# Attention scores from unsplit fp32 queries and keys, four 32-row products in four row groups

**Trace summary.** How to read it: one execution, slowest core, us unless ns; L and a number is a source line. 1 busy time by engine, 2 the same in 40 slices (tenths; PEclk the granted TensorE clock), 3 DMA queues, 4 the chain that set the end, 5 groups by cost and what they waited for, 6 DMA issues and landing times. The chain is left out here.

```text
span 4500.3 us, 90179 instructions
## 1 busy us (share of the span) xinstructions
PE 4079.4 (91%) x35796; PEld 3243.5 (72%) x35860; DVE 2895.8 (64%) x3724; ACT 2269.0 (50%) x3292; POOL 2228.7 (50%) x940
## 2 busy tenths in 40 slices
PE   3996999999999999999999876999999799699967
PEld 2775777777777777777777655877878677577753
DVE  3564788888888888888888655343342344344436
ACT  1111788888888888878888523222222211031113
POOL 0111888988988888898898302222222011102105
PEclk7998999999999999999999997999999899899978
DMA  3878999999999899989988443010000300110031
GB/s 115 299 277 267 347 339 330 335 331 328 347 335 338 310 332 327 348 316 334 342 316 313 165 140 116 19 37 20 19 19 10 110 19 19 54 66 26 22 107 75
DMA packets 314731, 896.74 MB, mean 199 GB/s; under 512 B 40388, under 2 KB 139716, under 8 KB 244868
## 3 DMA queue, kind: packets, MB, share of 16 engines
q1 hardware_dynamic: 300772, 849.95, 53.8%
q0 software_dynamic: 11808, 43.91, 2.7%
q10 hardware_dynamic: 1920, 0.01, 0.0%
HBM read 776.31 MB, written 109.05 MB: 197 GB/s over the span
## 5 line engine op out<-in xcount | busy, mean ns | idle before, releaser
L671 POOL TENSOR_TENSOR scores<-scores,mask 128x2048 f32<-128x2048 f32 x448 | 1827.7, 4120 | 291.3 <-DMA scores<-in_fside_Bx16xSxS 291.2
L772 DVE CUSTOM_DVE_ANT_0 scores<-ps_s,scores 128x2048 f32<-128x2048 f32 x512 | 1173.4, 2292 | 270.4 <-PE ps_s L686 141.9
L696 PE MATMUL ps_t<-ident,scores 128*128 128x128 f32 x8192 | 1119.4, 280 | 1.9 <-DVE probsT L779 1.8
L696 PEld LDWEIGHTS ps_t<-ident,scores 128*128 128x128 f32 x8192 | 886.0, 141 | 242.1 <-DVE probsT L779 128.5
L798 ACT ACTIVATE scores<-scores,neg_top 128x2048 f32<-128x2048 f32 x512 | 1026.5, 2005 | 42.7 <-DVE neg_top L772 33.2
L779 DVE COPY probsT<-ps_t 128x512 f32<-128x512 f32 x1024 | 694.1, 688 | 8.7 <-PE ps_t L696 7.6
L686 PE MATMUL ps_s<-keys,queries 128*128 128x512 f32 x2048 | 650.4, 435 | 45.5 <-DMA keys<-scratch_k 21.7
L805 ACT ACTIVATE probsT<-ps_t 128x512 f32<-128x512 f32 x1024 | 551.5, 589 | 59.0 <-PE ps_t L696 51.2
L730 PE MATMUL ps_pv<-probsT,values 128*32 128x128 f32 x16384 | 557.1, 276 | 0.9 <-DVE probsT L779 0.9
L730 PEld LDWEIGHTS ps_pv<-probsT,values 128*32 128x32 f32 x16384 | 419.4, 109 | 87.4 <-issue 86.6
L686 PEld LDWEIGHTS ps_s<-keys,queries 128*128 128x128 f32 x2048 | 356.9, 192 | 86.4 <-issue 38.1
(11 more groups left out here) (360 smaller groups left out, 5689.6 us busy)
## 6 DMA issues: line engine op xcount, KB each, us to landing
scores<-in_fside_Bx16xSxS SPq DMA_DIRECT2D x512, 1024.0 KB, 7.2
mask<-scratch_mask SPq DMA_DIRECT2D x128, 512.0 KB, 8.6
queries<-scratch_q SPq DMA_DIRECT2D x512, 64.0 KB, 3.6
keys<-scratch_k SPq DMA_DIRECT2D x128, 256.0 KB, 7.6
mask_rows<-in_mask_Bx1xSxS_bk POOLq DMA_DIRECT2D x8, 2048.0 KB, 10.7
scratch_mask<-mask_rows POOLq DMA_DIRECT2D x32, 512.0 KB, 5.9
xin<-in_x POOLq DMA_DIRECT2D x8, 1024.0 KB, 13.0
scratch_x<-xm SPq DMA_DIRECT2D x8, 1024.0 KB, 9.5
```

Source lines behind the costliest of these rows:

```text
L671: pool.tensor_tensor(scores[:, n % SLOTS], scores[:, n % SLOTS], mask[:, it % 2], ALU.add).then_inc(masked.sem, 1)
L696: last = pe.transpose(ps_t[:, bank, i * P:(i + 1) * P], scores[:, slot, kt * P:(kt + 1) * P], ident[:])
L772: dve.tensor_tensor_reduce(out=part, in0=ps_s[:], in1=part, scale=-1.0, scalar=-LOW, op0=ALU.add, op1=ALU.min, accum_out=neg_top[:, n % HG ...
```

**Timings so far.**

| What | Value |
|---|---|
| time, median of 3 runs | 4508.95 us (4500.1 to 4510.39) |
| profiled execution: its time, its span | 4501.8 us, 4500.3 us |
| TensorE busy, whole span | 4079.4 us (91%) |
| TensorE busy from 600 to 1200 us (attention) | 599.97 us of 600, granted clock 1.00 |
| VectorE, ScalarE, GpSimd busy in that stretch | 532.22, 505.36, 529.39 us |
| DMA share and rate in that stretch | 0.96, 338 GB/s |
| TensorE busy from 250 to 375 us (projection) | 110.55 us of 125, granted clock 0.97 |

**Task.**

```python
q = (x @ Wq + bq).reshape(B, S, N_HEAD, HEAD_DIM).transpose(0, 2, 1, 3)
k = (x @ Wk + bk).reshape(B, S, N_HEAD, HEAD_DIM).transpose(0, 2, 1, 3)
v = (x @ Wv + bv).reshape(B, S, N_HEAD, HEAD_DIM).transpose(0, 2, 1, 3)
scores = jnp.einsum('bhqd,bhkd->bhqk', q / math.sqrt(HEAD_DIM), k)
scores = scores + attention_bias
scores = jnp.where(src_mask, -jnp.inf, scores.astype(jnp.float32))
probs = jax.nn.softmax(scores, axis=-1).astype(v.dtype)
ctx = jnp.einsum('bhqk,bhkd->bhqd', probs, v)
```

**Patch.** Queries and keys are stored once, in fp32. The operands of one score product are 32 rows: the query tile is loaded four times, into four groups of 32 partitions, and each group holds another 512 of the 2048 key columns. The four products of a step use a row group each. The mask's products follow all four instead of standing between them. A group's keys are loaded together, in one place instead of four. In `project` VectorE no longer makes the two parts, and ScalarE writes into four buffers that the stores read.

```diff
 # project
-                                for part in range(2):
-                                    sp.dma_start(dst[b, p % KT, part, :, bass.ds(nb * CH, CH)], parts[p % PD][part][:].bitcast(F32))\
-                                      .then_inc(parts_out[p % PD].sem, 16)
+                                sp.dma_start(dst[b, p % KT, :, bass.ds(nb * CH, CH)], full[:, p % PD]).then_inc(full_out[p % PD].sem, 16)
...
                     for p in range(NQK):
-                        dve.wait_ge(full_ready.sem, full_ready.at(n * NQK + p))
-                        dve.wait_ge(parts_out[p % PD].sem, parts_out[p % PD].at(n * (NQK // PD) + p // PD - 1))
-                        hi, lo = parts[p % PD]
-                        dve.tensor_copy(hi[:], full[:, p % 2])
-                        dve.drain()
-                        dve.tensor_tensor(lo[:], full[:, p % 2], hi[:].bitcast(F32), ALU.subtract)\
-                           .then_inc(parts_ready.sem, 1)
...
 # attend
-        keys = [[k.sb(f"keys{gp}{h}", [P, seq], F32R) for h in range(HG)] for gp in range(2)]
-        queries = [k.sb(f"queries{j}", [P, HG, P], F32R) for j in range(2)]
+        keys = k.sb("keys", [P, 2, HG, MM])
+        queries = k.sb("queries", [P, 2, HG, P])
...
-                    for u in range(4):
-                        sp.dma_start(keys[g % 2][h][u * HD:(u + 1) * HD].bitcast(F32), k_v[g, u % 2, h]).then_inc(k_in[g % 2][h].sem, 16)
+                    for c in range(ROWS):
+                        sp.dma_start(keys[c * HD:(c + 1) * HD, g % 2], k_v[g, c]).then_inc(k_in[g % 2].sem, 16)
...
-                    for c in range(seq // MM):
-                        last = pe.matmul(ps_s[:, c * MM:(c + 1) * MM], queries[j][:, h, :], keys[gp][h][:, c * MM:(c + 1) * MM],
+                    for c in range(ROWS):
+                        rows = slice(c * HD, (c + 1) * HD)
+                        last = pe.matmul(ps_s[:, c * MM:(c + 1) * MM], queries[rows, j, h, :], keys[rows, gp, h, :],
                                          start=True, stop=s != PE_MASKED)
-                        if s == PE_MASKED:
+                    if s == PE_MASKED:
+                        for c in range(ROWS):
                             last = pe.matmul(ps_s[:, c * MM:(c + 1) * MM], ident16[:], mask[:, j, c * MM:(c + 1) * MM],
                                              start=False, stop=True)
```

More of the change, by code:

```diff
@@ L314, in project @@
         xT = [[k.sb(f"xT{j}{h}", [P, KT, CH], F32R) for h in ("hi", "lo")] for j in range(2)]
-        full = k.sb("full", [P, 2, CH])
-        parts = [[k.sb(f"part{j}{h}", [P, CH], F32R) for h in ("hi", "lo")] for j in range(PD)]
+        full = k.sb("full", [P, PD, CH])
         vt = k.sb("vt", [P, 2, dim])
@@ L330, in project @@
         full_ready = k.count("full_ready", early=4)
-        parts_ready = k.count("parts_ready", early=2)
-        parts_out = [k.count(f"parts_out{j}", early=1, unit=32) for j in range(PD)]
+        full_out = [k.count(f"full_out{j}", early=1, unit=16) for j in range(PD)]
         vt_ready = k.count("vt_ready", early=2)
@@ L371, in _ @@
                 sp.dma_start(b_v[:], d["L0_cond_bv"].partition_broadcast(P)).then_inc(consts, 16)
-                for c in x0_out + parts_out + v_out:
+                for c in x0_out + full_out + v_out:
                     sp.sem_inc(c.sem, c.head_start)
@@ L381, in _ @@
                             for p in range(NQK):
-                                sp.wait_ge(parts_ready.sem, parts_ready.at(n * NQK + p))
+                                sp.wait_ge(full_ready.sem, full_ready.at(n * NQK + p))
                                 dst = s["q"] if p < KT else s["k"]
-                                for part in range(2):
-                                    sp.dma_start(dst[b, p % KT, part, :, bass.ds(nb * CH, CH)], parts[p % PD][part][:].bitcast(F32))\
-                                      .then_inc(parts_out[p % PD].sem, 16)
+                                sp.dma_start(dst[b, p % KT, :, bass.ds(nb * CH, CH)], full[:, p % PD]).then_inc(full_out[p % PD].sem, 16)
                             for t in range(TPC):
@@ L393, in _ @@
                 for j in range(PD):
-                    sp.wait_ge(parts_out[j].sem, parts_out[j].at(n_chunks * NQK // PD - 1))
+                    sp.wait_ge(full_out[j].sem, full_out[j].at(n_chunks * NQK // PD - 1))
             @block.vector
             def _(dve):
-                for c in (xm_ready, lo_ready, parts_ready, vt_ready):
+                for c in (xm_ready, lo_ready, vt_ready):
                     dve.sem_inc(c.sem, c.head_start)
@@ L484, in chunk @@
                         act.wait_ge(qk_ready.sem, qk_ready.at(n * NQK + p))
-                        act.wait_ge(parts_ready.sem, parts_ready.at(n * NQK + p - 2))
-                        act.activation(full[:, p % 2], pqk[:, p % 4], ACT.Identity,
+                        act.wait_ge(full_out[p % PD].sem, full_out[p % PD].at(n * (NQK // PD) + p // PD - 1))
+                        act.activation(full[:, p % PD], pqk[:, p % 4], ACT.Identity,
                                        bias=b_qk[:, p // KT, p % KT:p % KT + 1],
@@ L548, in attend @@
     CT = 4
+    ROWS = seq // MM
     LOADS = NT // CT
@@ L555, in attend @@
     mask_v = s["mask"].rearrange("b (t p) m -> b t p m", p=P)
-    q_v = s["q"].rearrange("b g a (i r) (t m) -> (b g) t a r i m", i=HG, m=P)
-    k_v = s["k"].rearrange("b g a (i r) m -> (b g) a i r m", i=HG)
+    q_v = s["q"].rearrange("b g (i r) (t m) -> (b g) t r i m", i=HG, m=P)
+    k_v = s["k"].rearrange("b g (i r) (c m) -> (b g) c r i m", i=HG, m=MM)
     v_v = s["v"].rearrange("(b t p) (g m) -> b g p t m", p=P, b=batches, m=P)
     ctx_v = s["ctx"].rearrange("g p (t m) -> g t p m", m=P)
-    KEY_TILES = (3, 6, 9, 12)
+    KEY_TILE = 9
     VALUE_TILE = 13
@@ L580, in attend @@
         bias_in = [k.count(f"bias_in{i}", unit=16) for i in range(SLOTS)]
-        k_in = [[k.count(f"k_in{gp}{h}", unit=64) for h in range(HG)] for gp in range(2)]
+        k_in = [k.count(f"k_in{gp}", unit=64) for gp in range(2)]
         v_in = [k.count(f"v_in{gp}", unit=16) for gp in range(2)]
@@ L607, in _, with load_keys @@
             def _(sp):
-                def load_keys(g, h):
+                def load_keys(g):
                     if g >= 2:
-                        sp.wait_ge(qk_done.sem, qk_done.at((g - 1) * GH - HG + h))
-                    for u in range(4):
-                        sp.dma_start(keys[g % 2][h][u * HD:(u + 1) * HD].bitcast(F32), k_v[g, u % 2, h]).then_inc(k_in[g % 2][h].sem, 16)
+                        sp.wait_ge(qk_done.sem, qk_done.at((g - 1) * GH - 1))
+                    for c in range(ROWS):
+                        sp.dma_start(keys[c * HD:(c + 1) * HD, g % 2], k_v[g, c]).then_inc(k_in[g % 2].sem, 16)
                 def load_values(g):
@@ L626, in load_tile @@
                         sp.wait_ge(qk_done.sem, qk_done.at((it - 1) * HG - 1))
-                    for u in range(4):
-                        sp.dma_start(queries[j][u * HD:(u + 1) * HD].bitcast(F32), q_v[it // NT, it % NT, u // 2]).then_inc(q_in[j].sem, 16)
+                    for c in range(ROWS):
+                        sp.dma_start(queries[c * HD:(c + 1) * HD, j], q_v[it // NT, it % NT]).then_inc(q_in[j].sem, 16)
                 def load_bias(n):
@@ L645, in _ @@
                     for h in range(HG):
-                        if it == 0:
-                            load_keys(0, h)
+                        if it == 0 and h == 0:
+                            load_keys(0)
                         load_bias(it * HG + h)
@@ L652, in _ @@
                         load_values(0)
-                    if t in KEY_TILES and g + 1 < groups:
-                        load_keys(g + 1, KEY_TILES.index(t))
+                    if t == KEY_TILE and g + 1 < groups:
+                        load_keys(g + 1)
                     if t == VALUE_TILE and g + 1 < groups:
@@ L680, in qk @@
                         pe.wait_ge(mask_in[j].sem, mask_in[j].at(body))
-                    if new_group and j == 0:
-                        pe.wait_ge(k_in[gp][h].sem, k_in[gp][h].at(pair))
+                    if new_group and s == 0:
+                        pe.wait_ge(k_in[gp].sem, k_in[gp].at(pair))
                     if exists(n - 1, n_heads):
                         pe.wait_ge(scored.sem, scored.at(n - 1))
-                    for c in range(seq // MM):
-                        last = pe.matmul(ps_s[:, c * MM:(c + 1) * MM], queries[j][:, h, :], keys[gp][h][:, c * MM:(c + 1) * MM],
+                    for c in range(ROWS):
+                        rows = slice(c * HD, (c + 1) * HD)
+                        last = pe.matmul(ps_s[:, c * MM:(c + 1) * MM], queries[rows, j, h, :], keys[rows, gp, h, :],
                                          start=True, stop=s != PE_MASKED)
-                        if s == PE_MASKED:
+                    if s == PE_MASKED:
+                        for c in range(ROWS):
```

(4 more changed lines are left out.)

**Predicted.** The prediction took TensorE in attention, about 4 us a head paid 512 times, to bound the kernel. From 4509 us, plus 60 us for attention, less 25 us for the projection, it forecast 4544 us, range 4490 to 4600 us.

**After the run.** The edit cost 1.0% of the run time.

The changed kernel takes 4553.78 us (median of four runs, 4551.6 to 4557.25) against 4509.06 us: a ratio of 1.0104, 95% interval 1.0087 to 1.0122. It is slower by about 45 us. The profiled execution took 4551.6 us, with a span of 4550.1 us.

The account below looks back on a forecast made before the run.

Parts of the forecast that it names:

- The overlap of the four row groups: Attention's score products: the array works on four 32-row groups together, a set of eight instructions taking 0.96 to 0.97 us.
- The cost of a step: Attention on TensorE: net about +0.12 us a head, paid 512 times, about +60 us in all.
- the product itself gains only about 0.06 us: Attention's score set on TensorE: 1.03 us before, about 0.97 us as four row groups in unsplit fp32.
- never waits: Attention: TensorE has no idle time, one head's cycle being about 4 us of its work.
- The step in front of it: Between attention's transposes and its score set: entering the row groups costs some 0.16 to 0.20 us.
- The projection's gain: Projection: dropping two VectorE operations and half the stored bytes per query and key tile gains 25 us of some 30.
- Fewer key bytes gain nothing in attention: Attention's key loads: loading fewer bytes saves no time, 0 us, as TensorE never waits there.
- The way to a faster kernel: Attention: row-group entry hides behind the scores' release, gaining 31 us; with the projection's 25 us, 4453 us; faster 0.17.

**Why the prediction was right, and where its terms were off.**

**The main cause.** The kernel is slower because a step of attention, of which there are 512, takes 0.22 us more on TensorE, whose busy time fills the stretch measured (600.00 us of 600); over the steady part this is 108 us. The four-group product itself is not slow: issued a second time in a row it adds 0.86 us, against 3.43 us for eight fp32 instructions of 128 rows and 1.03 us for the old set. The loss lies at its two ends, where the array goes from 128-row transposes to 32-row products and back: 0.39 us a step beyond the set and the transposes in front of it. Less the 0.17 us by which the set is shorter than the old one, that is the 0.22 us. A tiny extra product in the transposes cost 0.46 us a step with 32 rows and 0.19 us with 128, so 0.27 us are due to the change of form alone. The rest of the 0.39 us was not taken apart further.

**The overlap of the four row groups, read from the closing stage: right.** The forecast took a set of eight instructions for about 0.96 us because that stage already ran this form. It is 0.86 us inside a run, and the groups do work together. The Trainium skill's page TensorE: Matmul & The Clock Gate, section "Measured speedup vs the span model", gives 3.07 times for four row tiles of 32 rows and 512 columns, and a span model without a term for entering or leaving the form. The runs here agree that the groups overlap, but not on the factor: it is 3.43 / 0.86 = 4.0 in a row of sets, and 3.43 / (0.59 + 1.07 - 0.41) = 2.7 for a single set between transposes, where the ends show as a term of their own.

**The cost of a step: right in kind, mis-sized.** The forecast was +0.12 us a head and +60 us; the trace shows +0.22 us in a step without the mask, 0.19 us in one with it, and +108 us in the steady part. The step that failed is "the product itself gains only about 0.06 us". In the closing stage two sets stood in a row, so one had only the way in, the other only the way out, and each showed 0.96 to 0.97 us. A set alone pays at both ends and shows 1.07 us. The product lost 0.04 us where 0.06 us of gain was forecast. Nor was a gain to be had there: in the kernel before, the transposes behind the set started about 0.05 us after VectorE had copied out the four transposes ahead of it, so a set shorter than the old 1.03 us would by this trace have waited for the copy. That TensorE "never waits" in attention held for its busy time and not for this wait. The step in front of it, forecast at 0.16 to 0.20 us, measured 0.59 - 0.41 = 0.18 us.

**The projection's gain: right in kind, mis-sized.** Forecast 25 us, measured 38.6 us to the first score product; the new projection with the old attention took 4469.35 us, 0.74% less than before. The forecast counted only TensorE's waits, "some 30 us" (seven of 3.2 to 4.6 us in the trace, 25 us together). After six of the seven the next products ran at half clock (granted 0.50 behind one of them, the 1.2 GHz level; products 0.43 us apart instead of 0.23), and that time came back too: some 55 such products, the projection's first ones included, are an estimated 11 us, and the granted clock of the projection went from 0.97 to 1.00. What made the waits stays argued: with every query and key tile stored twice the kernel took 4555.82 us, with VectorE's split put back 4550.67 us, so neither alone brings them back, and the two together were not run.

**A term that was missing.** "Fewer key bytes gain nothing in attention" held for the steady part, where the DMA share fell from 0.96 to 0.85 for no gain, but not for its start: the way from the first score product to the seventh score set took 17.7 us less, while with the old attention behind the new projection the first value product came as late after the first score product as before (29.4 us, against 19.1 us in the changed kernel).

**The sum.** The terms were +60 - 25 = +35 us; in the traces they are +108.4 - 38.6 - 17.7 - 2.3 = +49.8 us, and the times differ by 45 us. Two errors of opposite sign, 48 us on the step and some 34 us on what is gained before the steady part and at the end, nearly cancelled, so the closeness of 4544 to 4553.78 us owes something to luck.

**The way to a faster kernel did not come about.** It supposed that the way into the row groups hides behind a wait for the released scores. TensorE had no such wait to hide it in: in the run with the tiny 32-row product VectorE had released the scores 0.99 us before the set, and the way in was still 0.58 us.

**What to carry to other kernels.**

Four 32-row products side by side were as good here as the arithmetic says (4.0 times), but the array's form is changed at both ends of each set; put the packed sets next to each other, or count some 0.4 us, as measured here, for each set that stands alone between 128-row work. A queue whose busy time is full can still hide short waits: compare the starts with the end of what releases them before counting on a shorter product. When a row of the same form is borrowed from elsewhere in the trace, look at what its neighbours are: two sets in a row each hide one end. And in a stage with small waits, count what the clock loses behind each wait as well as the wait.

**What the runs showed of the hardware that was not expected.**

An fp32 product of only four columns in a full TensorE queue costs 0.19 us a time with 128 rows and 0.46 us with 32 rows: fewer rows made it dearer by 0.27 us.

Leaving the 32-row form was dearer than entering it for the tiny product: the distance to the transposes behind it grew by 0.17 us over the 128-row control, the distance in front of it by 0.10 us.

At a change of form the weight load was not taken ahead of its product: with 32 rows the tiny product's load started with it (1012.40 and 1012.41 us), with 128 rows 0.11 us earlier (1012.17 and 1012.28 us).

Two loads on the projection, each as heavy as in the kernel before, cost next to nothing one at a time (+2 and -3 us by the medians, less than the 5 us by which the kernel before differed between the two sets of measurements), where the kernel before, which had both, reached its first score product 38.6 us later.
